# Chunk inverses: joins of two batches in one slot, four link buffers, no dense products at round heads

## What was changed

Two batches share one slot: the two lie on 32 partitions each of `y_ps`, `Y` and `top`, so ScalarE copies `Y` once for both, 64 partitions at a time, and `link` once for both. The pairs come in the order of `BO`. `top` is loaded by four DMAs a step instead of two, so a step has eight block loads instead of six. There is one product of a kind in flight where there were two: `joined(y)` waits for the copy of `y - 1`. `link` has four buffers instead of two. The products that `busy` made at the head of each round are gone; the 12 at the head of the stage stay. The matmuls of the joins keep their number and shapes.

```diff
     KB = 3
+    RK = 4
+    BO = (0, 2, 1, 3)
+    NY = NT // 2
+    YT = BT // 2
     with ExitStack() as ctx:
...
         prod = [sb(f"ci_prod{i}", [P, 512]) for i in two]
-        top = [sb(f"ci_top{i}", [Q, 2, B * H, Q]) for i in range(RB)]
+        top = [sb(f"ci_top{i}", [2 * Q, 2, B // 2 * H, Q]) for i in range(RB)]
         half = [sb(f"ci_half{i}", [P, B * H, DK]) for i in range(RB)]
-        Y = [sb(f"ci_Y{i}", [Q, 2, H, Q]) for i in two]
-        link = [sb(f"ci_link{i}", [P, B, H // 2, DK]) for i in two]
+        Y = [sb(f"ci_Y{i}", [2 * Q, 2, H, Q]) for i in two]
+        link = [sb(f"ci_link{i}", [P, B, H // 2, DK]) for i in range(RK)]
         g_ps = [[psum(f"ci_gps{i}{e}") for e in two] for i in two]
...
         half_out = [sem(f"ci_half_out{i}") for i in range(RB)]
-        link_out = [sem(f"ci_link_out{i}") for i in two]
+        link_out = [sem(f"ci_link_out{i}") for i in range(RK)]
         block = ctx.enter_context(nc.Block("chunk_inverses"))
...
             q = y // B
-            return A[q % ST if q // ST < 3 else ST + q % ST], q, y % B
+            return A[q % ST if q // ST < 3 else ST + q % ST], q, BO[y % B]
...
                 q = (n - NT + BT) // B
-                return A[q % ST], q, n % B
+                return A[q % ST], q, BO[n % B]
             q = n // B
-            return A[q % ST if q < ST else ST + q % ST], q, n % B
+            return A[q % ST if q < ST else ST + q % ST], q, BO[n % B]
...
                 if q >= RB:
-                    sp.wait_ge(z_done, (q - RB + 1) * B)
+                    sp.wait_ge(z_done, (q - RB + 1) * 2)
                 block_of = lambda d, g: d[t, g].rearrange("b h r c -> r (b h) c")
                 for n in two:
-                    lo, hi = slice(2 * n * Q, (2 * n + 1) * Q), slice((2 * n + 1) * Q, (2 * n + 2) * Q)
-                    sp.dma_start(top[i][:, n], block_of(m.inv_d, 2 * n)).then_inc(blocks_in[i], 16)
+                    for a in two:
+                        sp.dma_start(top[i][a * Q:(a + 1) * Q, n],
+                                     m.inv_d[t, 2 * n, 2 * a:2 * a + 2].rearrange("b h r c -> r (b h) c"))\
+                            .then_inc(blocks_in[i], 16)
                 if q >= RB:
...
             def first_step():
-                sp.wait_ge(z_done, 3 * BT)
+                sp.wait_ge(z_done, 3 * YT)
                 sp.wait_ge(half_out[0], 16)
...
             def put_half(q):
-                sp.wait_ge(half_done, (q + 1) * B)
+                sp.wait_ge(half_done, (q + 1) * 2)
                 sp.dma_start(m.half_d[step(q)], half[q % RB][:]).then_inc(half_out[q % RB], 16)
...
             def put_link(q):
-                sp.wait_ge(link_done, (q + 1) * B)
+                sp.wait_ge(link_done, (q + 1) * 2)
                 for e in two:
                     sp.dma_start(m.link_d[step(q), :, :, 2 * e:2 * e + 2, :].rearrange("d b h c -> d b (h c)"),
-                                 link[q % 2][e * DK:(e + 1) * DK].rearrange("d b h c -> d b (h c)"))\
-                        .then_inc(link_out[q % 2], 16)
+                                 link[q % RK][e * DK:(e + 1) * DK].rearrange("d b h c -> d b (h c)"))\
+                        .then_inc(link_out[q % RK], 16)
...
                 sp.wait_ge(half_out[i], 16 * len(range(i, TB, RB)))
-            for i in two:
-                sp.wait_ge(link_out[i], 32 * (TB // 2))
+            for i in range(RK):
+                sp.wait_ge(link_out[i], 32 * (TB // RK))
             sp.wait_ge(m.first_in, 16 * 5)
...
             def gram(n):
-                k, b = n // B, n % B
-                if b == 0:
+                k, b = n // B, BO[n % B]
+                if n % B == 0:
                     if k < TB + KB:
...
-            def joined(x):
-                a, q, b = held(x)
-                if x >= 2:
-                    pe.wait_ge(Y_done, x - 1)
-                if x % BT == 0:
-                    if x:
-                        pe.wait_ge(Y_done, x)
-                    busy(x, 6)
-                if b == 0:
-                    pe.wait_ge(blocks_in[q % RB], 16 * 6 * (q // RB + 1))
-                if x % BT == 0:
-                    busy(x, 8)
+            def joined(y):
+                q, x = y // 2, 2 * y + 1
+                if y:
+                    pe.wait_ge(Y_done, y)
+                if y % 2 == 0:
+                    pe.wait_ge(blocks_in[q % RB], 16 * 8 * (q // RB + 1))
                 pe.wait_ge(A_done, x + 1 if x < BT else x + 1 + NT - BT if x < 3 * BT else NT)
                 for h in range(H):
-                    for n in two:
-                        lo, hi = slice(2 * n * Q, (2 * n + 1) * Q), slice((2 * n + 1) * Q, (2 * n + 2) * Q)
-                        ins = pe.matmul(y_ps[n][x % 2 * Q:(x % 2 + 1) * Q, h * Q:(h + 1) * Q], a[hi, b, h, lo],
-                                        half[q % RB][hi, b * H + h, Q:], start=True, stop=True)
+                    for e in two:
+                        a, _, b = held(2 * y + e)
+                        for n in two:
+                            lo, hi = slice(2 * n * Q, (2 * n + 1) * Q), slice((2 * n + 1) * Q, (2 * n + 2) * Q)
+                            ins = pe.matmul(y_ps[n][e * Q:(e + 1) * Q, h * Q:(h + 1) * Q], a[hi, b, h, lo],
+                                            half[q % RB][hi, b * H + h, Q:], start=True, stop=True)
                 ins.then_inc(y_done, 1)
...
-            def carried(x):
-                q, b = x // B, x % B
-                pe.wait_ge(Y_done, x + 1)
-                if x >= 2:
-                    pe.wait_ge(half_done, x - 1)
+            def carried(y):
+                q, c = y // 2, y % 2
+                pe.wait_ge(Y_done, y + 1)
+                if y:
+                    pe.wait_ge(half_done, y)
                 for h in range(H):
                     for n in two:
-                        r = 2 * n + x % 2
-                        ins = pe.matmul(x_ps[r * Q:(r + 1) * Q, h * Q:(h + 1) * Q], top[q % RB][:, n, b * H + h, :],
-                                        Y[x % 2][:, n, h, :], start=True, stop=True)
+                        for e in two:
+                            r = 2 * n + e
+                            ins = pe.matmul(x_ps[r * Q:(r + 1) * Q, h * Q:(h + 1) * Q],
+                                            top[q % RB][e * Q:(e + 1) * Q, n, c * H + h, :],
+                                            Y[y % 2][e * Q:(e + 1) * Q, n, h, :], start=True, stop=True)
                 ins.then_inc(x_done, 1)
...
-            def linked(x):
-                a, q, b = held(x)
-                pe.wait_ge(half_done, x + 1)
-                if x >= 1:
-                    pe.wait_ge(link_done, x)
-                for h in (0, 2, 1, 3):
-                    e, c = h // 2, h % 2
-                    ins = pe.matmul(z_ps[e * DK:(e + 1) * DK, c * DK:(c + 1) * DK], a[DK:P, b, h, 0:DK],
-                                    half[q % RB][DK:P, b * H + h, :], start=True, stop=True)
+            def linked(y):
+                q = y // 2
+                pe.wait_ge(half_done, y + 1)
+                if y:
+                    pe.wait_ge(link_done, y)
+                for i in two:
+                    a, _, b = held(2 * y + i)
+                    for h in (0, 2, 1, 3):
+                        e, c = h // 2, 2 * i + h % 2
+                        ins = pe.matmul(z_ps[e * DK:(e + 1) * DK, c * DK:(c + 1) * DK], a[DK:P, b, h, 0:DK],
+                                        half[q % RB][DK:P, b * H + h, :], start=True, stop=True)
                 ins.then_inc(z_done, 1)
...
                 gram(n)
-            for x in range(NT + 2):
-                if x < NT:
-                    joined(x)
-                if 1 <= x < NT + 1:
-                    carried(x - 1)
-                if x >= 2:
-                    linked(x - 2)
-                    if x - 2 < RA:
-                        gram(NT + x - 2)
+            for y in range(NY + 2):
+                if y < NY:
+                    joined(y)
+                if 1 <= y < NY + 1:
+                    carried(y - 1)
+                if y >= 2:
+                    linked(y - 2)
+                    if y - 2 < RA // 2:
+                        for i in two:
+                            gram(NT + 2 * (y - 2) + i)
...
                 if n >= NT:
-                    act.wait_ge(z_done, n - NT + 1)
+                    act.wait_ge(z_done, (n - NT) // 2 + 1)
                 elif q >= 2 * ST:
...
-            def keep_Y(x):
-                act.wait_ge(y_done, x + 1)
-                if x >= 2:
-                    act.wait_ge(x_done, x - 1)
+            def keep_Y(y):
+                act.wait_ge(y_done, y + 1)
+                if y >= 2:
+                    act.wait_ge(x_done, y - 1)
                 for n in two:
-                    ins = act.activation(Y[x % 2][:, n].rearrange("p h c -> p (h c)"),
-                                         y_ps[n][x % 2 * Q:(x % 2 + 1) * Q, 0:H * Q], ACT.Copy)
```

(52 more changed lines are left out.)

## What the kernel has to compute

```python
tri = jnp.triu(jnp.ones((chunk, chunk), bool), 0)
T = jnp.where(tri, 0.0, -(kb @ jnp.swapaxes(k, -1, -2)))
for i in range(1, chunk):
    T = T.at[..., i, :].add(jnp.einsum('...j,...jl->...l', T[..., i, :], T))
T = T + jnp.eye(chunk, dtype=T.dtype)
u = T @ v
w = T @ kb
...
def step(S, xs):
    qi, ki, ui, wi = xs
    attn = jnp.where(fmask, 0.0, qi @ jnp.swapaxes(ki, -1, -2))
    u2 = ui - wi @ S
    oi = qi @ S + attn @ u2
    return (S + jnp.swapaxes(ki, -1, -2) @ u2, oi)
```

## Where the time went without the edit

| | |
|---|---|
| time before, median of three | 2583.56 us (2578.44 to 2598.16) |
| span of the profiled execution | 2587.5 us |
| TensorE busy | 2394.4 us, 93% |
| VectorE busy | 1655.0 us, 64% |
| ScalarE busy | 1109.5 us, 43% |
| GpSimd busy | 616.3 us, 24% |

### Profiler output for the unedited kernel

The page is one execution under the profiler, slowest core; times in us unless marked ns, Lnnn a source line. Parts: engine busy times, 40 slices in busy tenths (PEclk is TensorE's granted clock), DMA queues, the critical chain, the costliest instruction groups (busy, mean ns, idle before and its releaser), DMA issues.

```text
span 2587.5 us, 41994 instructions
## 1 busy us (share of the span) xinstructions
PE 2394.4 (93%) x14594; PEld 1659.7 (64%) x14594; DVE 1655.0 (64%) x4354; ACT 1109.5 (43%) x2350; POOL 616.3 (24%) x417
## 2 busy tenths in 40 slices
PE   6899997667897999979999999999999999999998
PEld 4466665555676888845666666666666666666665
DVE  4487886449922566525767676667667676766675
ACT  2477876346663222224334424433443344244331
POOL 1145554031101111211312231222123132312210
PEclk9999998787667999989999999999999999999999
DMA  5447556978767767421202210220122022101000
GB/s 166 162 149 219 174 166 192 270 212 203 212 155 223 217 204 225 156 74 49 58 1 58 58 50 9 58 58 13 45 59 58 1 58 58 43 15 58 9 9 8
DMA packets 376312, 272.14 MB, mean 105 GB/s; under 512 B 199714, under 2 KB 333794, under 8 KB 373906
## 3 DMA queue, kind: packets, MB, share of 16 engines
q1 hardware_dynamic: 371474, 243.85, 33.6%
q0 software_dynamic: 4640, 25.73, 2.9%
HBM read 168.60 MB, written 100.93 MB: 104 GB/s over the span
## 4 chain that ended last, share of the span: by engine, by line
PE 43%; DVE 9%; issue 3%; POOL 2%; ACT 0%; DMA 0%; DVEq 0%; SPq 0%; POOLq 0%; ACTq 0%
PE mx_dn L2002 16%; PE mx_up L1988 15%; PE mx_m L1938 4%; DVE mx_acc L2316 4%; PE mx_m L1965 2%; POOL mx_rms L1894 2%; PE mx_m L1942 1%; PE mx_m L1979 1%; DVE hl L2224 1%; DVE mx_st L2214 1%; DVE hl L2199 1%; DVE hl L2188 1%; DVE mx_rms L2193 1%; PE mx_m L1973 1%; PE mx_m L1947 1%
## 5 line engine op out<-in xcount | busy, mean ns | idle before, releaser
L2316 DVE SCALAR_TENSOR_TENSOR mx_acc<-mx_dn,mx_comb,mx_acc 128x256 f32<-128x256 f32 x1024 | 424.3, 478 | 356.6 <-PE mx_dn L2002 352.7
L2002 PE MATMUL mx_dn<-mx_edn,mx_hs 128*128 128x256 f32 x2048 | 487.7, 381 | 0.0
L1988 PE MATMUL mx_up<-mx_h2T,mx_eup 128*128 128x512 f32 x1024 | 484.3, 595 | 0.0
L2002 PEld LDWEIGHTS mx_dn<-mx_edn,mx_hs 128*128 128x128 f32 x2048 | 384.4, 190 | 145.6 <-issue 91.0
L2090 ACT ACTIVATE mx_hs<-mx_up 128x512 f32<-128x512 f32 x320 | 190.8, 596 | 625.8 <-PE mx_up L1988 625.1
L1988 PEld LDWEIGHTS mx_up<-mx_h2T,mx_eup 128*128 128x128 f32 x1024 | 190.9, 190 | 156.1 <-issue 145.2
L675 DVE SCALAR_TENSOR_TENSOR cv_acc<-cv_pre,conv_w,cv_acc 128x512 f32<-128x512 f32 x288 | 215.7, 750 | 78.2 <-ACT cv_acc L597 71.3
L539 PE MATMUL cv_pj<-cv_hT,wqkv 128*128 128x512 f32 x384 | 181.8, 604 | 12.7 <-ACT cv_acc L597 7.7
L713 POOL TENSOR_TENSOR rn<-cv_ss,half_pow 128x8 f32 x64 | 127.5, 1992 | 13.2 <-POOL cv_ss L709 13.2
L1880 POOL TENSOR_TENSOR mx_st<-mx_tmp,root_pow 128x24 f32<-128x24 f32 x30 | 124.6, 4168 | 20.1 <-DVE mx_tmp L2142 20.1
L1938 PE MATMUL mx_m<-mx_hT,wr 128*128 128x512 f32 x256 | 122.2, 601 | 3.3 <-DMA mx_x<-_attn_hidden_states_dram 2.5
(11 more groups left out here) (292 smaller groups left out, 3998.7 us busy)
## 6 DMA issues: line engine op xcount, KB each, us to landing
kqT_d<-cv_kqc SPq DMA_DIRECT2D x16, 1024.0 KB, 8.5
vf_d<-cv_vf SPq DMA_DIRECT2D x16, 1024.0 KB, 5.4
fl_toep<-taps_d SPq DMA_DIRECT2D x32, 392.0 KB, 7.3
ds_kqT<-kqT_d SPq DMA_DIRECT2D x10, 1024.0 KB, 5.9
fl_v<-vf_d SPq DMA_DIRECT2D x8, 1216.0 KB
ci_kT<-kqT_d POOLq DMA_DIRECT2D x19, 512.0 KB, 5.7
fl_d<-fl_out POOLq DMA_DIRECT2D x8, 1029.0 KB, 7.2
xin<-_attn_hidden_states_dram SPq DMA_DIRECT2D x16, 512.0 KB, 4.3
```

The lines of the kernel that those rows point to most:

```text
L1988: ins = pe.matmul(up_ps[x % 2][:], lhs, h2T[i][:, k, :], start=(k == 0), stop=(k == KD - 1))
L2002: ins = pe.matmul(dn_ps[(i + n) % 2][:, j, :], hs[x % 4][:, j * P:(j + 1) * P], rhs, start=(x == 0 and j % 2 == 0) or x >= NS, stop=(x >= ...
L2316: ins = dve.scalar_tensor_tensor(out=acc[i][:, j, :], in0=dn_ps[(i + n) % 2][:, j, :], scalar=comb[i][:, j, e:e + 1], in1=acc[i][:, j, :], ...
```

## On the chip

The edit hardly moved the run time (-0.38%).

The kernel after took 2578.89 us (median of 20 runs), the kernel before in the same comparison 2589.25 us: a ratio of 0.9962, 95% interval 0.9948 to 0.9976. (One of the 20 runs of the kernel before took 4783.57 us; the median hardly feels it.) The prediction had 2557 us and a range from 2544 to 2572.

What follows compares the result with a forecast made beforehand. The prediction took the TensorE-ScalarE chain of the joins as the bound: about 54 us of savings taken alone, limited by the last inverse and round four's loads to 26 us, all passed on, giving 2557 us, range 2544 to 2572.

Steps and rivals of the forecast that it cites:

- The last inverse caps the gain: Round four needs the last inverse, whose transpose leaves GpSimd at 731.4 us and lands at 738.8, untouched by the change.
- joins can begin at about 746.5: Round four: after the inverse lands, SyncE issues eight block loads, some 5 us; joins begin 28 us earlier than 774.9.
- Round four takes 26 to 28 us at 6.5 us a step: Round four is not fed ahead: loads wait for the stored half, with two more issues queued; it ends near 775 us.
- The next stage's first loads cost about 1 us: End of the joins: the five loads for the next stage come right behind and cost about 1 us.
- The products with unused result and the link waits lie on the chain and go: Between 636 and 803 us, products holding TensorE 26.6 us and ScalarE's 17.2 us waits for link buffers both go.
- Nothing counted for pairing in the first two rounds: Gram products share the slots and TensorE at the low clock sets the pace: no gain; last two rounds some 5 us each.
- The way to the other side: Joins: TensorE stays at the low clock and 32 more SyncE issues starve every round, some 15 us each; about 2590 us.

## Afterwards

### Why the prediction missed

The direction held, and the size did not: 26 us were forecast, 10.4 us came (2589.25 to 2578.89), 8.7 us in the traces up to the start of the next stage, the scan. The main cause: after the change the joins are paced by SyncE's queue, which issues all their loads and stores in one order. Between 660 and 800 us it waited 26.1 us for copied halves before, and 1.7 us after. Making it issue four more block loads a step, with the same bytes, cost 21.8 us (2595.72 for 2573.91 us, side by side); four fewer, by having GpSimd issue them, brought the next stage 10 us nearer in the trace.

How large the gain is in the kernel's time is less certain. Timed a second time, the change took 20.9 us less than the kernel before (2573.91 for 2594.78 us), close to the forecast, while its trace had the scan only 10.0 us nearer to the last inverse than before, as against 9.3 us in the first. So the joins account for about 10 us of it; what the other 10 us may be is in the last section.

Point by point:

- The last inverse caps the gain, because round four can't begin before it. Right as a bound: the issue of its transpose stayed at 732.0 us for 731.4. But it wasn't the binding one.
- The step that failed first: "joins can begin at about 746.5". It took SyncE to be free when the inverse landed, at 738.8 us by the forecast. The queue was still busy with stores and loads of round three and began this step's loads at 747.1; they took 5.1 us to issue, as forecast, and round four began at 754.8 us, 8.3 us late. With the top loads issued by GpSimd, SyncE did wait for the inverse, and round four began 16.0 us after the inverse's issue, where the forecast had 15.1 and the change 22.8 and 24.2 us in its two traces.
- Round four takes 26 to 28 us at 6.5 us a step. It took 31.8 us (754.8 to 786.6). The issues ended at 752.1, 758.0, 766.9 and 774.8, so 7.6 us a step: the term was too small. Part of it is that issues of 0.5 us stretch when the DMA engines are loaded: cutting the bytes of the block loads by a third brought the scan 7.7 us nearer. But with GpSimd issuing the top loads the round still took 30.2 us, and SyncE then waited 35.4 us between 660 and 800 us for halves to be stored; so the number of issues is the smaller part here. TensorE also paused inside groups of products, where the kernel has no wait, for 0.96, 2.15 and 1.78 us in this round; why is open.
- The joins so ended 11.6 us later than forecast (786.6 for 775).
- The next stage's first loads cost about 1 us. From the joins' end to the scan it took 7 us more than before (14.3 for 7.3). What was waited for last was not these loads but the last store of `half`, which stands behind them in SyncE's queue. It was issued 4.6 us after its data was ready, where it had been 0.02 us, and took 10.5 us to land, where it had been 7.6. In all nine traces it landed some 3.2 us behind the last of the five loads, which fits that the loads' transfer holds it back; no run moved the loads away. They were issued at 781.0 us, 5.6 us ahead of the joins' end where it had been 9.7 us, and the last took 12.9 us to land for 9.2 us before. 11.6 and some 6 us are the miss at the start of the scan (800.9 for 783.6).
- The products with unused result and the link waits lie on the chain and go. Half right. Without the products alone, the kernel before gained 14.6 us up to the scan in its trace, more than the full change's 9.3 and 10.0 us. Put back into the kernel after, the products did not delay the scan, which came 4.0 to 4.6 us earlier: TensorE waits for blocks at the heads, 15.4 us at the head of round two, and the granted clock was higher (0.59 to 0.78 for 0.50).
- Nothing counted for pairing in the first two rounds. TensorE's work did shrink there, from 2.6 us a batch to 4.05 us a pair. In round one this was off the path, as TensorE then waited 15.4 us for the blocks of round two; for round two it was not separated.
- The way to the other side, that 32 more issues starve the rounds, named the right mechanism. I gave it to a tail of my range, and in the traces up to the scan it went with a loss of two thirds of the gain.

The Trainium skill, in "DMA: Bandwidth & Descriptors" under the heading that issuing engines are not separate DMA queues, says that starting DMAs from several engines saves only the issuing engine's own time. The traces agree: 48 loads moved to GpSimd landed in 3.0 us, as on SyncE, and only SyncE's queue got shorter. It adds that this time is usually small beside the DMA. One issue is small here too, 0.48 us where a load landed in 2.5 us; in one queue the issues added up to what paced the stage.

### What to carry to other kernels

Before a change takes work off the busiest engine, count the issues of the queue that feeds it, step by step, and look at how long that queue waits for results. Once this wait is used up, the queue sets the pace: here its 26.1 us fell to 1.7 us, and what else the engines saved was not passed on. A layout that splits one DMA into two of half the size is not free where one queue issues everything in order. And look at what stands in that same order at the end of the stage: here the last store of results stood behind the next stage's first loads, and the next stage waited for it 7 us longer though the compute had ended early.

### What was not expected of the hardware

TensorE's clock at the start of the scan differs from run to run of the same kernel. In the first trace of the change the granted clock was 1.00, that is 2.4 GHz, from 809 us on, 8 us after the scan began. In the second it stayed at 0.50, 1.2 GHz, for 30 us from 798 us on, with TensorE busy for 8.0 of the first 10 us and without a break in the 20 behind them; the windows give us, busy of PE, PEld, DVE, ACT and POOL with counts, granted clock, DMA share and GB/s:

```profile
808.00:818.00 10.00, 10.00 (x62) 8.75 (x63) 3.48 (x10) 1.17 (x5) 2.32 (x4) 0.50 1.01 309
818.00:828.00 10.00, 10.00 (x64) 8.75 (x62) 3.00 (x8) 1.17 (x5) 2.33 (x4) 0.50 0.02 6
828.00:838.00 10.00, 10.00 (x113) 8.87 (x111) 5.78 (x16) 2.35 (x10) 0.00 (x0) 1.00 0.32 90
```

At the low clock 62 records pass in 10 us, at the high one 113. The scan took 307.8 us there and 298.1 us in the first trace, from its first work to the start of its last copy of `ds_U`. Of the nine traces one more had the long scan, that of the kernel with a third fewer bytes in its block loads (308.0 us); the other six had 297.5 to 298.6 us. This 10 us is as large as the change itself, and what brings it about was not tested.

The times without a trace go the same way. The kernel before has 33 runs with a granted clock on record beside the experiments. Averaged over the run the clock was 0.942 or more in 20 of them, and these took 2577.95 to 2592.79 us; it was 0.941 or less in the other 13, and these took 2592.30 to 2602.02 us. Where the change came out 20.9 us faster, the second kind was 8 of the 13 runs of the kernel before, in the other comparison with clocks on record 5 of 20. So part of the difference between a gain of 10.4 and one of 20.9 us may be which kind the medians fell on; that is not shown.

One slot with gram products took 4.05 us for a pair in the kernel after (its products for `linked` began at 642.53, 646.58 and 650.63 us) at the low clock, where two slots of the kernel before took 5.17 us (651.13 to 656.30 us) at the same clock, with the same number and shapes of matmuls. The eight `linked` products of a pair took 1.12 us, and twice 0.69 us before. Why was not tested.
